# Issuing the first weights, and all loads behind them, after five warm-up matmuls of a two-layer graph kernel

## The edit

A semaphore `x_under_way` is raised by the fifth of the 16 warm-up matmuls. SyncE waits for it behind the load of its half of `x`, ahead of `wq_cols`; ScalarE waits for it behind its half of `x`, ahead of `wk`. The warm-ups themselves remain 16.

```diff
-    WARM_UPS = 16
+    WARM_UPS, HEAD_START = 16, 5
...
             sp.dma_start(x_in[0][:, X_PARTS[1]], x_rows[0][:, X_PARTS[1]]).then_inc(x_landed[0][1], DMA)
+            sp.wait_ge(x_under_way, 1)
             sp.dma_start(wq_sb[:], wq_cols).then_inc(w0_landed, DMA)
...
             nc.scalar.dma_start(x_in[0][:, X_PARTS[0]], x_rows[0][:, X_PARTS[0]]).then_inc(x_landed[0][0], DMA)
+            act.wait_ge(x_under_way, 1)
             nc.scalar.dma_start(wk_sb[:], wk).then_inc(w0_landed, DMA)
...
             def warm_up(times):
                 for _ in range(times):
-                    nc.tensor.matmul(ps[:, BANK_WARM, 0:P], ones[:], ones[:], start=True, stop=True)
+                    mm = nc.tensor.matmul(ps[:, BANK_WARM, 0:P], ones[:], ones[:], start=True, stop=True)
+                return mm
 
             pe.wait_ge(ones_ready, 1)
-            warm_up(WARM_UPS)
+            warm_up(HEAD_START).then_inc(x_under_way, 1)
+            warm_up(WARM_UPS - HEAD_START)
```

More of the change, by code:

```diff
@@ L132, in graph_layers_kernel @@
         mask_landed = [sem(f"mask_landed{i}") for i in range(B)]
-        w0_landed, wqk_landed = sem("w0_landed"), sem("wqk_landed")
+        x_under_way, w0_landed, wqk_landed = sem("x_under_way"), sem("w0_landed"), sem("wqk_landed")
         wv_landed, wv1_landed, bv_landed = sem("wv_landed"), sem("wv1_landed"), sem("bv_landed")
```

## The program it belongs to

```python
# layer 1: attention weighted by the adjacency
h = relu(layernorm(x))
q, k, v = h @ Wq.T + bq, h @ Wk.T + bk, h @ Wv.T + bv
w = adj * exp(q @ k.T)
x = x + (w / sum(w, axis=2)) @ v
# layer 2: one softmax over the nodes
h = relu(layernorm(x))
q, k = split(h @ Wqk); v = h @ Wv1
w = mask * sum(q * (adj @ (k * mask)), axis=-1) / sqrt(256)
x = x + softmax(w)[:, None] * v
```

## Where the time went without the edit

| what | value |
|---|---|
| time, median of 3 runs | 82.31 us (80.53 to 143.54) |
| the profiled execution | 81.4 us, its span 79.6 us on the slowest core |
| spans of the eight cores | 77.3 to 79.6 us |
| PE busy | 73.5 us, 92% of the span |
| DVE busy | 54.8 us, 69% |
| ACT, POOL busy | 31.5 us and 23.2 us |
| moved by DMA | 8.59 MB, on average 108 GB/s over the span |

### One profiled run, no edit

The page is one execution under the profiler, slowest core; times in us unless marked ns, Lnnn a source line. Parts: engine busy times, 40 slices in busy tenths (PEclk is TensorE's granted clock), DMA queues, the critical chain, the costliest instruction groups (busy, mean ns, idle before and its releaser), DMA issues.

```text
span 79.6 us, 1208 instructions; the slowest of 8 cores (77.3 to 79.6 us)
## 1 busy us (share of the span) xinstructions
PE 73.5 (92%) x438; PEld 64.9 (82%) x438; DVE 54.8 (69%) x151; ACT 31.5 (40%) x59; POOL 23.2 (29%) x26
## 2 busy tenths in 40 slices
PE   5997379999999999999999999999999999999950
PEld 5996359898888889999988888999889868888940
DVE  0000947997979972998986998967988733776570
ACT  1500037286999735400396978000054051204300
POOL 4000050004499000000549999600420000215500
DMA  0889998699999978300000000000000000000545
GB/s 1 198 178 208 295 225 132 126 314 347 228 291 354 270 150 307 146 0 8 0 0 0 0 4 0 0 0 0 0 0 8 0 0 0 0 0 0 198 141 189
DMA packets 6101, 8.59 MB, mean 108 GB/s; under 512 B 336, under 2 KB 3536, under 8 KB 6096
## 3 DMA queue, kind: packets, MB, share of 16 engines
q1 hardware_dynamic: 5680, 8.00, 35.8%
q10 hardware_dynamic: 416, 0.52, 2.5%
HBM read 7.48 MB, written 1.05 MB: 107 GB/s over the span
## 4 chain that ended last, share of the span: by engine, by line
PE 71%; issue 9%; DMA 9%; DVE 4%; POOL 3%; ACT 1%; POOLq 0%
PE ps L616 67%; DMA x_in<-x 9%; PE ps L623 3%; POOL rstd L210 3%; DVE st L377 2%; DVE sTl L423 1%; ACT s2Th L295 1%; DVE x L606 1%; PE ps L756 0%; PE ps L752 0%; PE ps L748 0%; DVE ve L390 0%; DVE mom L382 0%; DVE nmr L401 0%; DVE mom L387 0%
## 5 line engine op out<-in xcount | busy, mean ns | idle before, releaser
L210 POOL TENSOR_TENSOR rstd<-ve,neg_half 128x4 f32<-128x4 f32 x4 | 4.6, 1138 | 33.9 <-DVE ve L390 33.9
L222 POOL TENSOR_TENSOR adj_in<-adj_in,mask_all 128x512 f32<-128x512 f32 x8 | 10.1, 1294 | 1.0 <-DVE xn L407 1.0
L616 PE MATMUL ps<-vh,Ph 128*128 128x258 f32 x32 | 8.1, 285 | 0.0
L616 PE MATMUL ps<-vl,Ph 128*128 128x258 f32 x32 | 8.0, 284 | 0.0
L377 DVE BATCH_NORM_STATS2 st<-x_in 128x6 f32<-128x256 f32 x8 | 2.8, 414 | 6.8 <-DMA x_in<-x 6.8
L761 PE MATMUL ps<-ones 128*128 128x128 f32 x32 | 6.5, 397 | 1.0 <-POOL ones L229 1.0
L761 PEld LDWEIGHTS ps<-ones 128*128 128x128 f32 x32 | 6.3, 308 | 1.0 <-POOL ones L229 1.0
L227 POOL TENSOR_TENSOR x<-sv,x 128x256 f32<-128x256 f32 x4 | 2.9, 735 | 14.2 <-ACT sv L305 14.2
L443 DVE TENSOR_TENSOR ps<-ps,adjT_in 128x512 f32<-128x512 f32 x8 | 5.6, 698 | 1.6 <-ACT ps L283 1.6
L616 PE MATMUL ps<-hTh,sTh 128*128 128x512 f32 x16 | 6.6, 411 | 0.1
L257 ACT ACTIVATE xn<-x_in,nmr,rstd 128x256 f32<-128x256 f32 x5 | 2.9, 600 | 8.8 <-DVE nmr L401 8.8
(11 more groups left out here) (139 smaller groups left out, 198.2 us busy)
## 6 DMA issues: line engine op xcount, KB each, us to landing
adjT_in<-adjT SPq DMA_DIRECT2D x2, 1024.0 KB, 14.9
adj_in<-adj SPq DMA_DIRECT2D x2, 1024.0 KB, 16.2
x_in<-x SPq DMA_DIRECT2D x1, 512.0 KB, 11.6
wqkT_sb<-wqkT SPq DMA_DIRECT2D x1, 512.0 KB, 12.2
mask_all<-nodemask SPq DMA_DIRECT2D x2, 256.0 KB, 15.7
out<-x SPq DMA_DIRECT2D x2, 256.0 KB, 2.5
out<-x SPq DMA_DIRECT2D x4, 128.0 KB, 2.0
wq_sb<-wq_cols SPq DMA_DIRECT2D x1, 262.0 KB, 5.9
```

Source lines behind the costliest of these rows:

```text
L210: nc.gpsimd.tensor_tensor(rstd[:], ve[:], neg_half[:], ALU.pow).then_inc(rstd_sem, 1)
L222: nc.gpsimd.tensor_tensor(adj_t, adj_t, mask_all[n.number][:], ALU.mult).then_inc(adjm_ready, 1)
L616: mm = nc.tensor.matmul(out_ap, stationary, moving, start=begins and i == 0, stop=ends and i == len(pairs) - 1)
```

## Measured

New time over old: 1.039, so slower.

The changed kernel took 84.13 us (median of 4 runs, 83.62 to 84.78); its ratio to the kernel before is 1.039, with a 95% interval of 1.034 to 1.044. In half of its executions (9 of the 18 taken beside the experiments) the kernel before also has one or two cores with a mean clock of 0.958 to 0.979 and takes 81.9 to 84.1 us; the ratios here leave such executions and slower ones out, so they are larger than the quotients of the medians (here 84.13 by 82.31, or 1.022).

A forecast was written before the change was run, and what follows sets the result against it. The prediction took the start of the first graph's scores, held by x and the first weights, as the bound. It put -1.1 us at the projection, carried 1.0 us from 81.4 us to 80.4 us, range 78.7 to 82.2 us.

The forecast's parts named there:

- the projection 1.1 us earlier: Ahead of the first scores: M0 and the transposes start earlier, xn no longer holds them, in sum -1.1 us at the projection.
- the end 1.0 us earlier: At the kernel's end: 1.0 us of the gain is carried through, from the profiled 81.4 us to 80.4 us.
- The load of x alone: At the start: 512 KB of x, alone from about 2.2 us, need some 2.6 us, landing near 5.3 us, not 7.8 us.
- x and the first weights both had to come earlier for a gain: Ahead of the first scores: x and the first weights end nearly together, so both must come earlier for a gain.
- The weights, issued 2 us later: Ahead of M0: issued some 2 us later into nearly empty queues, they land near 8.5 us, against 9.26 us.
- The sum: Ahead of the projection: 518 KB of weights at 200 GB/s from 5 us, then M0 and transposes; -1.1 us in all.
- M0 was to take 2.0 us: Between weights and transposes: M0 takes 2.0 us, so the transposes start near 10.6 us, about 1.1 us earlier.
- The strongest way to the other side: Ahead of M0: mostly fixed landing time puts weights 2 us later, about 11.3 us, giving about 83.3 us; slower: chance 0.10.
- The second x: Behind the projection: its 1.9 us of slack is eaten by an earlier DVE and a later issue; part may be lost.

## Afterwards

### Why the prediction was wrong

The main cause of the slowdown is the clock of the TensorE. With the change, the first weights land so long after the end of the warm-ups that the PE idles 2 to 3 us on some cores. Its granted clock then falls from 1.00 to 0.50, and the first stage runs at half speed: M0, the product of the first two weights, takes 3.80 us instead of 2.00 us, and the slowest core goes from M0 to the first scores in 12.49 us, where a core with full clock takes 9.78 us. That is 2.71 us on the core that sets the time. Two runs show it from both sides: with eight more warm-ups and all loads issued as late as in the change, the ratio to the kernel before fell from 1.039 (1.034 to 1.044) to 1.007 (1.001 to 1.013); with six warm-ups fewer in the kernel before and no load moved, it was 1.030 (1.014 to 1.046). The difference of the first two ratios, 3.2% of about 81 us, is 2.6 us and agrees with the 2.71 us of the trace.

The forecast had the projection 1.1 us earlier and the end 1.0 us earlier; on the slowest cores of the two profiles the first scores came 2.83 us later. That is made up of 0.87 us for the later weights, 2.71 us for the clock, and 0.75 us gained because M0's successors no longer waited for x. Point by point:

- The load of x alone was to land near 5.3 us. It did: the statistics of x start at 4.2 to 5.1 us on the eight cores, against 4.3 to 7.8 us before. (By its own figures, 2.6 us from 2.2 us on, the estimate gives 4.8 us; where the other half microsecond came from is not said.)
- x and the first weights both had to come earlier for a gain. This fits the traces, but the forecast read x's weight from one core. On the slowest core of before, the wait for x made the way from M0 to the scores 10.53 us long; the full-clock way without that wait is 9.78 us. So the early x was worth 0.75 us there, and nothing on the four cores where x had landed by 4.4 us before.
- The weights, issued 2 us later, were to land near 8.5 us, earlier than the 9.26 us of before. This is the first step that failed. M0, which follows them at once where the PE is idle, started at 8.0 to 10.1 us (median 8.9 us, against 8.2 us before), on the slowest core 0.87 us later than before and 1.6 us later than forecast. The sum let the weights flow from 5 us without a gap (518 KB at its 200 GB/s take 2.6 us and would end at 7.6 us, not the 8 us it gives). But with nothing queued behind x the DMA of the slowest core moved only 82 GB/s from 4 to 6 us, against 180 before (over the eight cores 69 to 153, against 135 to 231). From 5 to 6 us it moved 33 GB/s: x had landed, and the weights, issued at 3.54 us, hardly flowed yet. The 196 KB less in these 2 us are 0.77 us at the 256 GB/s of the next stretch (an estimate), near the 0.87 us. With the two weights issued behind x at once, and only the later loads held back, there was no such gap (179 GB/s), M0 started by 8.7 us, and the ratio was 0.999 (0.993 to 1.005).
- M0 was to take 2.0 us. This is the step that cost the most: it took 3.80 us. The sum carried over a duration measured at full clock, and nothing in it asked whether the clock would last if the weights came late; it gave the idle time ahead of M0 no price beyond its own length.
- The strongest way to the other side was weights that land 2 us later, and 83.3 us. The side was right, the way was not, so that the nearness of 83.3 us to the measured 84.13 us is luck. The weights landed 0.87 us later and not 2 us, and with the clock kept up by eight more warm-ups their lateness and those warm-ups together cost 0.7%.
- The second x has 1.9 us of slack, of which the forecast let a part be lost, with 0.1 us carried for it. No loss showed: it was issued later but took 7.8 us and not 11.6 us to land on the slowest core, the way from the first scores to the end stayed at 59.7 us (59.8 us before), and holding back all loads behind the weights alone left the time the same.

The forecast also argued from one core, where the metric takes the slowest of eight. Five of the eight cores of the changed kernel ended at 77.5 to 78.9 us, within the 77.3 to 79.6 us of before; the time was set by the core on which the weights landed last.

The Trainium skill says in "TensorE: Matmul & The Clock Gate", section "HAM oscillation — how this bites in real kernels", that a wait for a transfer between groups of matmuls can throttle the engine, so that the next group begins at the lower clock. The trace agrees: 0.50 from 10 to 16 us behind an idle time of 2.94 us. The Trainium skill's page "DMA: Bandwidth & Descriptors", section "Rules for kernel authors", advises to issue a transfer early and to wait for it late, so that the fixed cost of its setup is overlapped. The runs are in keeping with it: weights held back to 3.53 us left a stretch of 82 GB/s, and weights issued by 1.27 us, behind x, left none (179 GB/s). That a fixed cost made the gap was not tested by itself.

### What to carry to other kernels

Before a load that a TensorE stage waits for is moved, compare its landing on the latest core with the end of the work that keeps the engine busy, and price the idle time at the lower clock and not only at its length. To give one load precedence, queue the next one right behind it and hold back only what nothing waits for yet: here a wait between the two left the DMA at 82 GB/s for 2 us, where it had moved 180. Warm-ups have to end close to the landing they bridge (1.65 us ahead of it was close enough here, 2.94 us was not); if the landing moves, so must their number.

### What the runs showed of the hardware

- Nearly the same idle time was followed by either clock. Over the profiles of the five kernels, M0 ran at full clock (1.90 to 2.01 us) behind all idle times up to 2.00 us, and at half clock for all or part of its length (2.83 to 3.80 us) behind all from 2.40 to 3.56 us; between 2.06 and 2.36 us both happened (2.36 us on a core of the kernel before with M0 in 2.00 us, 2.06 us on a core of the changed kernel with M0 in 3.43 us).
- How often an execution had a core with a mean clock of 0.958 to 0.979 broadly went with the idle time ahead of M0: 4 of 4 for the changed kernel, 5 of 5 for the kernel before with ten warm-ups, 9 of 18 for the kernel before, 2 of 9 for the changed kernel with 24 warm-ups, 1 of 10 with the weights issued behind x at once. The median of all executions of the last was 80.64 us, against 82.14 us of the 18 of the kernel before. So that order may be worth something where every execution counts; but where the clock fell in the executions without a trace was not seen, and the counts are small.
- The record of the clock seems to miss some falls. In the kernel with ten warm-ups, cores 2 and 4 have a recorded clock of 1.00 throughout, yet their M0 took 3.79 us behind 3.09 and 2.83 us of idle time, exactly as on core 0, which shows 0.50. Core 2:

```profile
8.73 3.79 PE L616 MATMUL ps<-wq_sb,wk_sb 128*128 128x257 f32 x8 [3.09 <-DMA wk_sb<-wk]
```

The Trainium skill warns of this in "TensorE: Matmul & The Clock Gate", section "Seeing it yourself": clock events in a trace have been seen to be unreliable. This run agrees, and the durations of equal matmuls are a second sign to read beside them.
